# Graph network, summing messages: one tile in four split into rounded parts, and gathers that skip the padding

### What is the reference?

```
agg  = segment_sum(x[src], edge_type * n + dst)          # sum over the edges of one relation into one node
mean = agg / max(count, 1)
h1   = sum over r of mean[r] @ W_rel[r] + x @ W_root + b # 34 relations
xw   = h1 @ W_gcn
out  = segment_sum(xw[src] * dinv[src] * dinv[dst], dst) + xw * dinv**2 + b_gcn
```

### Which lines change?

Five edits.

1. In each group of four tiles the last (u = 3 and u = 7, `SPLIT`) is no longer multiplied in float32. ScalarE writes `mhi` = gathered row times edge weight, rounded to float32r; VectorE writes `mlo` = the same product minus `mhi`; VectorE's one-hot `hot1` carries no weight. TensorE does `hot1.T @ mhi` and `hot1.T @ mlo`, each as 512 and 256 columns in float32r.
2. Every gather has a bounds check against the last row of `msg_dram`, and an index beyond it is not an error: that row is not read.
3. The slots of pairs that don't occur get 2^20 added, and the table index of a padding place is now the last pair of the table (node 1279, relation 33), which never occurs.
4. Because a skipped row leaves what was in the buffer, VectorE first sets all 8 buffers to zero, and this instruction, not TensorE, now raises `s_us` by 8.
5. Three semaphores of the first block are gone; their waits go by three others with higher counts, on the same events.

```diff
@@ first block, vector @@
-                    v.tensor_tensor(slot_at[:, :], sflat_f[:, :], real[:, :], ALU.mult)
+                    link(v.scalar_tensor_tensor(sflat_f[:, :], sflat_f[:, :], -float(NP * RELATIONS - 1), real[:, :], ALU.add, ALU.mult))
+                    v.tensor_scalar(slot_at[:, :], sflat_f[:, :], float(NP * RELATIONS - 1), None, ALU.add)
@@ slots @@
-                    v.tensor_copy(pairi[:, 0, :, :], slots[:, :, :]).then_inc(s_tables, 1)
+                    link(v.tensor_scalar(in_tile[:, :, :], present[:, :, :], -float(ABSENT), float(ABSENT), ALU.mult, ALU.add))
+                    v.tensor_tensor(pairi[:, 0, :, :], slots[:, :, :], in_tile[:, :, :], ALU.add).then_inc(s_tables, 1)
@@ message sums @@
+            hot1 = sb("hot1", [P, 2, P], f32r)
+            mhi = sb("mhi", [P, 2, DIM], f32r)
+            mlo = sb("mlo", [P, 2, DIM], f32r)
+            SPLIT = (GT - 1, RING - 1)
...
                                 pool.indirect_dma_start(mg[:, u, :], None, msg_dram,
-                                                        bass.IndirectOffsetOnAxis(slot_of[:, t:t + 1], 0)).then_inc(s_mg[u], 16)
+                                                        bass.IndirectOffsetOnAxis(slot_of[:, t:t + 1], 0),
+                                                        bounds_check=REL_TILES * P - 1, oob_is_err=False).then_inc(s_mg[u], 16)
...
                     split_weights_high(act, wg, wghi, s_wgh)
+                    groups = pairs(act)
+                    with act.Fori(0, GROUPS // 2) as i:
+                        with act.If(i * 2 < groups):
+                            for n, u in enumerate(SPLIT):
+                                act.wait_ge(s_mg[u], i * 16 + 16)
+                                act.wait_ge(s_us, i * RING + (u + 1))
+                                nc.scalar.activation(mhi[:, n, :], mg[:, u, :], ACT.Copy,
+                                                     scale=weight[:, ds(i * RING + u, 1)]).then_inc(s_mh, 1)
...
+                    def rest(n, ready, t):
+                        dve.wait_ge(s_mh, ready)
+                        v.scalar_tensor_tensor(mlo[:, n, :], mg[:, SPLIT[n], :], weight[:, ds(t, 1)],
+                                               mhi[:, n, :].bitcast(f32), ALU.mult, ALU.subtract).then_inc(s_ml, 1)
...
+                                if u in SPLIT:
+                                    v.tensor_scalar(hot1[:, u // GT, :], iota16[:, 0:P], etab[:, ds(t, 1), F_DLOC], None,
+                                                    ALU.is_equal).then_inc(s_hd, 1)
+                                else:
...
                                 if u == GT - 1:
                                     with dve.If(i > 0):
                                         add(i * 2, i * RING + RING, i * 2 + 1, 1)
+                                    rest(0, i * 2 + 1, i * RING + (GT - 1))
                             add(i * 2 + 1, i * RING + (RING + GT), i * 2 + 2, 0)
+                            rest(1, i * 2 + 2, i * RING + (RING - 1))
+                    v.memset(mg[:, :, :].rearrange("p u c -> p (u c)"), 0.0).then_inc(s_us, RING)
                     groups = pairs(dve)
...
-                    pe.sem_inc(s_us, RING)
...
-                                    pe.wait_ge(s_mg[u], i * 16 + 16)
-                                    for a, w in ((0, 512), (512, 256)):
-                                        last = nc.tensor.matmul(banks(2 * g, DIM)[:, a:a + w], hotd[:, u, :], mg[:, u, a:a + w],
-                                                                start=(q == 0), stop=(q == GT - 1))
+                                    if u in SPLIT:
+                                        pe.wait_ge(s_ml, i * 2 + (g + 1))
+                                        parts = ((hot1[:, g, :], mhi[:, g, :]), (hot1[:, g, :], mlo[:, g, :]))
+                                    else:
+                                        pe.wait_ge(s_mg[u], i * 16 + 16)
+                                        parts = ((hotd[:, u, :], mg[:, u, :]),)
+                                    for n, (h_, m_) in enumerate(parts):
+                                        for a, w in ((0, 512), (512, 256)):
+                                            last = nc.tensor.matmul(banks(2 * g, DIM)[:, a:a + w], h_, m_[:, a:a + w],
+                                                                    start=(q == 0), stop=(q == GT - 1 and n == len(parts) - 1))
                                     last.then_inc(s_us, 1)
```

More of the change, by code:

```diff
@@ L47 @@
 TABLE_COLS = -(-REL_TILES // P)
+ABSENT = 1 << 20
 CC = NP + RELATIONS
@@ L319, in gnn_kernel @@
                 "h0_turned", "h0_moved", "uv_products", "uv_row", "uv_turned"))
-            s_w2r, s_p2, s_f2d, s_f2r, s_f2t = (sem(n) for n in (
-                "w2_early_in", "att2_in", "att2_products", "att2_rows", "att2_turned"))
+            s_w2r, s_p2 = sem("w2_early_in"), sem("att2_in")
             EACH = 8
@@ L407, in _ @@
                             u = j // 7
-                            act.wait_ge(s_f2d, u + 1)
-                            nc.scalar.copy(fold2[:, 512 * u:512 * u + 512], PS[:2, 7, :]).then_inc(s_f2r, 1)
+                            act.wait_ge(s_foldd, u + 2)
+                            nc.scalar.copy(fold2[:, 512 * u:512 * u + 512], PS[:2, 7, :]).then_inc(s_foldr, 1)
                         if j in (5, 9):
                             score_rows(j // 4 - 1)
-                    act.wait_ge(s_f2t, 1)
+                    act.wait_ge(s_foldt, 2)
                     nc.scalar.copy(w2A[:, :, :].rearrange("p k c -> p (k c)"), PS[:, 4, 480:480 + 2 * KH])
@@ L577, in scores @@
                         if n == 1:
-                            pe.wait_ge(s_f2r, 2)
+                            pe.wait_ge(s_foldr, 3)
                         if n >= 2:
@@ L590, in fold_second @@
                         if u:
-                            pe.wait_ge(s_f2r, 1)
+                            pe.wait_ge(s_foldr, 2)
                         for o in range(o0, o0 + n):
@@ L595, in fold_second @@
                         if o == KD - 1:
-                            last.then_inc(s_f2d, 1)
+                            last.then_inc(s_foldd, 1)
                     pe.wait_ge(s_fold, 1)
@@ L607, in _ @@
                         last = nc.tensor.transpose(PS[:, 4, 480 + 2 * k:480 + 2 * k + 2], fold2[:, k * P:(k + 1) * P], ident[:2, :2])
-                    last.then_inc(s_f2t, 1)
+                    last.then_inc(s_foldt, 1)
                     scores(2)
@@ L1739, in gnn_kernel @@
             hotd = sb("hotd", [P, RING, P])
+            hot1 = sb("hot1", [P, 2, P], f32r)
+            mhi = sb("mhi", [P, 2, DIM], f32r)
+            mlo = sb("mlo", [P, 2, DIM], f32r)
+            s_mh, s_ml = sem("messages_high"), sem("messages_split")
+            SPLIT = (GT - 1, RING - 1)
             s_mg = [sem(f"messages_in{u}") for u in range(RING)]
@@ L1786, in sums @@
                                 dve.wait_ge(s_us, t + 1)
-                                v.tensor_scalar(hotd[:, u, :], iota16[:, 0:P], etab[:, ds(t, 1), F_DLOC], weight[:, ds(t, 1)],
-                                                ALU.is_equal, ALU.mult).then_inc(s_hd, 1)
+                                if u in SPLIT:
+                                    v.tensor_scalar(hot1[:, u // GT, :], iota16[:, 0:P], etab[:, ds(t, 1), F_DLOC], None,
+                                                    ALU.is_equal).then_inc(s_hd, 1)
+                                else:
+                                    v.tensor_scalar(hotd[:, u, :], iota16[:, 0:P], etab[:, ds(t, 1), F_DLOC], weight[:, ds(t, 1)],
+                                                    ALU.is_equal, ALU.mult).then_inc(s_hd, 1)
                                 if u == GT - 1:
```

### Where does the old version spend its time?

How to read it: one execution, slowest core, us unless ns; L and a number is a source line. 1 busy time by engine, 2 the same in 40 slices (tenths; PEclk the granted TensorE clock), 3 DMA queues, 4 the chain that set the end, 5 groups by cost and what they waited for, 6 DMA issues and landing times. The chain is left out here.

```text
span 2470.3 us, 45924 instructions
## 1 busy us (share of the span) xinstructions
PE 2264.0 (92%) x14397; PEld 1826.2 (74%) x14442; DVE 1445.3 (59%) x2081; ACT 701.9 (28%) x995; POOL 691.8 (28%) x686
## 2 busy tenths in 40 slices
PE   7989898588888897699999999999999998999999
PEld 4666653588857776588888888888888884555878
DVE  8789979999967785334444444444444433433322
ACT  4257621355521234213222222222222210000210
POOL 0000000000037377034444444442111107775000
PEclk9999999799998999799999999999999998999999
DMA  4000012011027421435566556655556529887022
GB/s 169 1 2 0 3 43 84 25 43 44 22 55 281 154 109 60 178 115 191 187 213 211 190 181 199 218 192 193 179 204 215 192 96 347 295 303 242 1 76 72
DMA packets 129472, 344.86 MB, mean 140 GB/s; under 512 B 26583, under 2 KB 46082, under 8 KB 129272
## 3 DMA queue, kind: packets, MB, share of 16 engines
q1 hardware_dynamic: 72330, 161.85, 19.0%
q0 software_dynamic: 37168, 127.24, 15.8%
q10 hardware_dynamic: 19902, 54.81, 5.7%
HBM read 254.27 MB, written 89.56 MB: 139 GB/s over the span
## 5 line engine op out<-in xcount | busy, mean ns | idle before, releaser
L1696 PE MATMUL PS<-whi,ghi 128*128 (+1 forms) x1752 | 461.4, 344 | 0.0
L1696 PE MATMUL PS<-whi,glo 128*128 (+1 forms) x1752 | 454.6, 341 | 0.0
L1696 PE MATMUL PS<-wlo,ghi 128*128 (+1 forms) x1752 | 448.6, 337 | 0.0
L178 POOL DMA_INDIRECT slot_of<-slot_table,slot_at x176 | 188.5, 1071 | 793.0 <-DMA slot_table<-region_x 708.1
L1580 ACT CAST ghi<-PS 128x768 fp32r<-128x768 f32 x147 | 117.8, 802 | 745.9 <-issue 350.9
L1545 POOL DMA_INDIRECT region_h<-h_dram,rtab x137 | 148.4, 1083 | 578.6 <-PE PS L1682 562.9
L1696 PEld LDWEIGHTS PS<-wlo,ghi 128*128 128x128 f32 x1752 | 266.3, 188 | 39.6
L1696 PEld LDWEIGHTS PS<-whi,glo 128*128 128x128 f32 x1752 | 267.7, 188 | 37.4
L1696 PEld LDWEIGHTS PS<-whi,ghi 128*128 128x128 f32 x1752 | 268.9, 189 | 35.6
L1626 DVE TENSOR_TENSOR glo<-PS,ghi 128x768 fp32r<-128x768 f32 x147 | 140.8, 958 | 248.8 <-ACT ghi L1580 248.8
L1639 DVE COPY region_h<-PS 128x768 f32<-128x768 f32 x136 | 129.9, 955 | 245.4 <-PE PS L1696 241.0
(11 more groups left out here) (309 smaller groups left out, 3104.3 us busy)
## 6 DMA issues: line engine op xcount, KB each, us to landing
wraw<-in_L_gnn_W_rel_dram SPq DMA_DIRECT2D x34, 2304.0 KB
msg_dram<-region_h ACTq DMA_DIRECT2D x136, 384.0 KB
msg_dram<-CT SPq DMA_DIRECT2D x54, 384.0 KB
region_p<-m_rows SPq DMA_DIRECT2D x16, 640.0 KB, 4.8
ct_dram<-CT SPq DMA_DIRECT2D x1, 6400.0 KB, 28.7
region_h<-ct_dram SPq DMA_DIRECT2D x10, 640.0 KB, 4.7
region_p<-in_L_gnn_W_dram SPq DMA_DIRECT2D x2, 3072.0 KB, 11.4
region_h<-uv_rows SPq DMA_DIRECT2D x8, 640.0 KB, 3.7
```

Of the source, the lines that this page charges most:

```text
L178: pool.indirect_dma_start(result[:, t:t + 1], None, table, bass.IndirectOffsetOnAxis(index[:, t:t + 1], 0)).then_inc(done[c % 2], 16)
L1696: last = nc.tensor.matmul(banks(2 + 2 * u, DIM)[:, a:a + w], g[:, u, k, :], w_[:, slot, k, a:a + w].rearrange("p o n -> p (o n)"), start=( ...
```

### How fast was the old version?

| | us |
|---|---|
| median of 3 runs | 2475.6 |
| lowest and highest | 2460.09, 2475.6 |
| the profiled execution | 2472.44 |
| its span, first to last instruction | 2470.3 |

### What happened to the run time?

The edit cost 0.7% of the run time.

The changed kernel takes **2492.1 us** (median of 18 runs, 2474.7 to 2498.2) against 2475.6 for the kernel before (18 runs on the same chip, 2458.7 to 2481.2): a ratio of 1.007, 95% interval 1.0051 to 1.009. The forecast was 2479 and "within 1%, slightly slower". The sign and "within 1%" held; the loss is 16.5 us where I had 3.4.

What follows compares the result with a forecast made beforehand. TensorE bounds the loop, GpSimd at 97% of its pace. First gather 2044.3, plus gathers 219.1, W_gcn 2.0, holds 9.5, last tile 7.2: +3.7, with tables +4.2 us; forecast 2479, range 2455 to 2502 (forecast's own 2470 to 2496).

Steps and rivals of the forecast that it cites:

- TensorE's part: Message sums: a group costs TensorE 4.57 us with a split tile of 0.70; taken alone, 26 us less.
- GpSimd delivers no faster than 5.01 us a group: Message sums: GpSimd's own pace is 97% of TensorE's, so at most 6.6 us can be had.
- The new chain: Split tile: ScalarE's weighting 0.85 us, VectorE's rest 0.95, running 5.53 to 6.48 us after its gather's start; covered by the ring.
- The holds: Gathers starting inside VectorE's two-operand rest wait for its end: 0.22 us once a group, 9.5 us over 43.
- disputed rule: Shared VectorE and GpSimd port: whether whoever comes first locks it for its whole instruction, so the rest also waits for gathers.
- third rival: VectorE's rest also waits for the gather in progress, next gather held 0.65 us: 19 us more, 2498; 12 in 100.
- The checked gather: Bounds check on GpSimd's 176 gathers: taken as 0, bounds 19 us saved to 167 us added.
- first rival: Checked gather takes longer on GpSimd: each 0.1 us costs 17.6 us, over 1% from 0.12; 18 in 100.
- The start: Block start: all gathers wait for a 5.2 us fill, so the first starts 4.0 us later.
- W_gcn's split: VectorE's 5.09 us split of W_gcn: TensorE idles some 4 us once, GpSimd feels about 2.0 as now.
- my +3.7: End of the block: last addition starts at 2282.1 where it started at 2278.4.
- the tables: Table edits: one more linked operation ahead of the counting stage, on the path, 0.52 us.

Runs made afterwards that it cites:

- after: The whole change, all five edits, against the kernel before: 2492.1 us, ratio 1.007.
- the skip alone: Kernel before plus bounds check, fill and new slots, every tile still multiplied in float32: 2480.3 us, ratio 1.0029.

### Why was the prediction right, and where it was not?

**TensorE's part: right.** Groups of 4.57 us when gathers allow it, which leaves 0.70 us for the split tile beside three of 1.29. **That GpSimd delivers no faster than 5.01 us a group: right**, and it decides the case: TensorE has gaps, and the change's gain is nowhere in the run.

**The new chain: nearly right.** ScalarE 0.935 us (I took 0.85), the rest 1.018 (0.95), starting 5.72 us after its gather's start at the median (5.53).

**The holds: right in kind, too dear.** The excess of after is 7.0 us in all; less 1.1 beside W_gcn's subtractions, 5.9 us stand where I had 43 x 0.22 = 9.5. Two steps were off. I had every group collide: of the 34 gathers of after that start inside a rest, 25 are longer, since the checked gather moved the fifth next one later, to 5 x 1.30 = 6.50, and the gathers' own slips move the phase on. And I had a held gather wait for the rest's end and then take its whole time, where it gets 0.13 us back; the 0.87, 0.83 and 0.81 us that I read after the ends in the earlier trace rows, against 0.947, had already said so.

On the disputed rule: in 35 of the 44 groups of after the rest began while a gather was in progress, and none of these rests took over 1.02 us (the two longest, 1.032 and 1.033, began just ahead of a gather), so a gather does not hold VectorE for its whole instruction, and the third rival with its 0.65 us falls. The Trainium skill, page SBUF — State Buffer, section Who interferes with whom, describes a lock that whoever comes first keeps for the whole instruction; here VectorE's operation keeps it so, the gather for under 0.1 us. The section's inference that a tensor_tensor does not stall descriptor writing fits the gathers that were already under way, and not those that start inside the operation: the 2.12 us of the earlier trace rows, and 8.5 against 2.2 us of excess for the same operation with its second operand in SBUF or in PSUM. Such a gather also reads its row numbers, `slot_of`, from SBUF, and the same section says that an operation with two SBUF inputs contends with a GpSimd instruction that reads SBUF; that it is this read which waits is not shown by a run.

**The checked gather: wrong.** "I take 0" was the step that failed, and the largest single error of the sum. The bounds I gave (-19 to +167 us) held it; the reason for 0, that the time does not follow the data's size, was true and did not bear on the check, which is work per gather on GpSimd. Measured 0.051 us each, 8.9 us. It is the first rival's mechanism at less than half of the 0.12 us from which it was to decide.

**The start: 6.0 us for 4.0.** The fill's 5.18 us was right; it began 1.4 us after the block's first DMA where I had 0.1, and the first gather started 0.86 us after its end, where I had 0.1.

**W_gcn's split: wrong about GpSimd.** I said that TensorE idles some 4 us once (4.37 measured) and that GpSimd, with its ring, would feel 2.0 us as now. It felt 5.6: 1.1 in its three gathers and 4.5 waiting. I had the ring cover the stop as it does now, but TensorE came back at a clock of 0.57 and gave buffers back slowly. With the start's waits of 1.7 and some small ones, waits and W_gcn together are 7.9 us for 2.0.

The sum in the block: pace +8.4 (1.300 for 1.252 us, 175 times), waits and W_gcn +5.9, start +2.0, end +0.3, holds -3.6: 13.0 us over my +3.7, where 13.4 are missing (17.1 less 3.7). The 0.4 left is the pace's rounding, 0.998 and 0.305 being 1.303. In the tables two operations (0.375 and 0.268 us) stand where one took 0.376, 0.27 more for my 0.52. "Within 1%, slightly slower" was right because GpSimd's pace forbids the gain; the size was short because I gave GpSimd, the engine that I had named as the bound, a new operation at price 0, and its waits no more than today's. That 2492.1 lies inside the forecast's own 2470 to 2496 is in part luck: that range was drawn for holds of 0 to 0.6 us a group, and what filled it were terms that it was not drawn for, while the holds came out lower.

### What carries over to other kernels?

When the second engine runs at 97% of the bound's pace, a saving on the bound is worth at most those 3%, and the change must then be costed as if the second engine were the bound already: each option on its instructions, each fill ahead of it, each collision counts in full. A stop of TensorE was paid twice here, once in idle time (4.37 us) and once in a lower clock after it, so what it waits for should not stand behind long work on another engine. And an unknown addition to the bound's instruction, executed 176 times, should be measured alone before it is put into a sum: neither 0 nor the middle of the bounds (74 us) was near its 8.9.

### What did the hardware show that I had not expected?

- A bound on an indirect gather of 128 rows costs 0.05 us on GpSimd (947 to 998 ns), the same whether no row is skipped or many; the 15 tiles that only pad land in 2.1 to 3.4 us with the skip alone where they took 4.9 to 6.2 before, so the skip saves transfer and not issue.
- A gather that starts inside a VectorE operation with two operands in SBUF ends 0.82 us after it (up to 1.74 us for 0.95 beside the rests), unless it starts in the operation's first 0.09 or last 0.15 us; inside the same operation with one operand in PSUM it is not longer (27 of 27).
- The gather holds such an operation too, but only near its own start: eight rests into whose first 0.03 to 0.09 us a gather fell took 1.022 to 1.077 us for 1.02; rests that began later in a gather were not longer.
- Gathers whose 128 places all read one row land in 4.9 to 6.2 us where the median is 4.6 (that the one row is the cause was not isolated).
- TensorE's granted clock was 0.57 over the 7 us after an idle time of 4.37 us, and 0.66 over the 5 us in which one of 2.06 us ended.
